# Where a bias is added: TensorE's accumulation or VectorE's passes, in a four-layer graph attention kernel

### What does this kernel compute?

```python
def _gat_layer(x, W, a_src, a_dst, b, src, dst, n_nodes):
    h = x @ W
    e = leaky_relu((h @ a_src)[src] + (h @ a_dst)[dst], 0.2)
    w = exp(e - segment_max(e, dst)[dst])
    alpha = w / segment_sum(w, dst)[dst]
    return segment_sum(h[src] * alpha[:, None], dst) + b

h = relu(_gat_layer(x, W1, ..., b1));    y = _gat_layer(h, W2, ..., b2)     # layers one, two
x = layernorm(x + y)
h = elu(gat_layer(x, W1', ..., b1', heads=8));  y = gat_layer(h, W2', ..., b2', heads=1)  # three, four
out = layernorm(x + y)
```

### What does the change do?

Product B and the fourth product (kinds K and C) get one more matmul for each half, which adds the bias: two rows of ones against a high and a low row of the bias. ACT evicts K and C as it did B. The aggregation of C adds no bias, and a C tile of one round skips it: ACT and DVE read the gathered row directly. The two rows of each bias are made by DVE in step 15 of X. The mask is stored packed, made by 51 small operations in place of 10, and the indices of layers three and four are computed in step 78 in place of step 12 of A.

```diff
-    number([it for it in every if it.kind in "XAKC"], "evac_dve")
-    number([it for it in plan.products if it.kind == "B"], "evac_act")
+    number([it for it in every if it.kind in "XA"], "evac_dve")
+    number([it for it in plan.products if it.kind in "BKC"], "evac_act")
...
-    number([it for it in every if it.kind in "BCD" or (it.kind == "A" and not it.plain)], "agg", 3)
+    number([it for it in every if it.kind in "BD" or (it.kind == "A" and not it.plain) or (it.kind == "C" and it.softens)], "agg", 3)
...
@@ tensor: product(it, half)
+                biased = it.kind in "BKC" and not it.narrow
...
+                if biased:
+                    if it is first_q["B"]:
+                        pe.wait_ge(s["b_hl"], 1)
+                    r = 0 if it.kind == "B" else 32
+                    ins = nc.tensor.matmul(ps_h[q % 2][:, half, c0:c1], ones_hl[r:r + 2, :], bias_hl[r:r + 2, half * HC + c0:half * HC + c1],
+                                           start=False, stop=True)
...
@@ scalar: evacuate(it, half)
+                if it.kind != "K" and it.tile < T2:
+                    if it.kind == "B":
+                        ins = nc.scalar.copy(e_dst8[:, it.tile - L2, :], p[:, 1, HC + 8:HC + 16])
+                    else:
+                        ins = nc.scalar.copy(e_dst4[:, it.tile - L2:it.tile - L2 + 1], p[:, 1, HC + 1:HC + 2])
...
+                n = HC + (8 if it.kind == "B" else 2)
+                nc.scalar.copy(h[:, HC:HC + n], p[:, 1, 0:n]).then_inc(s["evac_act"], 1)
...
@@ scalar: ELU
-                    else:
+                    elif it.softens:
                         act.wait_ge(s["agg"], it.no["agg"] + 1)
                         v = acc[it.buf["agg"]][:, :]
+                    else:
+                        landed(act, it)
+                        v = ring[:, it.slots[0], 0:D]
...
@@ vector: aggregate(it)
                 if it.kind == "C":
-                    if R == 1:
-                        nc.vector.tensor_tensor(o[:, :], row(0), bias[1][:, 0:D], ALU.add).then_inc(s["agg"], 1)
-                        return
...
                     link("scaled", ins)
-                    link("acc", nc.vector.tensor_tensor(o[:, :], row(0), bias[1][:, 0:D], ALU.add))
                     for r in range(1, R):
-                        ins = nc.vector.tensor_tensor(o[:, :], o[:, :], row(r), ALU.add)
+                        ins = nc.vector.tensor_tensor(o[:, :], row(0) if r == 1 else o[:, :], row(r), ALU.add)
...
@@ vector: sort_steps(g)
+                if g == 15:
+                    dve.wait_ge(s["b_in"], 32)
+                    bias_l = placed[0:34, 0:10, :].rearrange("p c a -> p (c a)")[:, 0:WW]
+                    nc.vector.tensor_copy(ones_hl[:, :], ones_f[0:34, :])
+                    link("p_dve", nc.vector.tensor_copy(bias_hl[:, :], bias_f[:, :]))
+                    link("p_dve", nc.vector.tensor_tensor(bias_l, bias_f[:, :], bias_hl[:, :].bitcast(F32), ALU.subtract))
+                    for r in (0, 32):
+                        b = bias_hl[r:r + 2, :]
+                        link("p_dve", nc.vector.tensor_scalar(b, b.bitcast(F32), ident[r:r + 2, r:r + 1], None, ALU.mult))
+                        ins = nc.vector.scalar_tensor_tensor(out=b, in0=bias_l[r:r + 2, :], scalar=ident[r:r + 2, r + 1:r + 2], in1=b.bitcast(F32),
+                                                             op0=ALU.mult, op1=ALU.add)
...
-                    for r in range(NR):
-                        ins = nc.vector.tensor_scalar(far_mask[:, :, r + 1], deg_f[:, 0:T1], float(r), -BIG, ALU.is_le, ALU.mult)
+                    for t in range(T1):
+                        m = MCOL[t] + 1
+                        ins = nc.vector.tensor_scalar(far_mask[:, m:MCOL[t + 1]], round_no[:, 0:MCOL[t + 1] - m], deg_f[:, t:t + 1], -BIG, ALU.is_ge, ALU.mult)
```

More of the change, by code:

```diff
@@ L74 @@
 NCOL = COL[NR]
+MCOL = tuple(itertools.accumulate([0] + [1 + sum(l <= t < u for l, u in SPANS) for t in range(SPANS[0][1])]))
 NTILE = 79
@@ L311, in fast_path @@
         three_halves = sb("f_three_halves", [P, 1])
-        far_mask = sb("far_mask", [P, T1, NR + 1])
+        bias_hl = sb("bias_hl", [34, WW], F32R)
+        ones_hl = sb("ones_hl", [34, P], F32R)
+        far_mask = sb("far_mask", [P, MCOL[T1]])
         pairs = sb("pairs", [P, NCOL, 2], I32)
@@ L315, in fast_path @@
         idx_h = sb("idx_h", [P, NCOL], I32)
-        far_f = sb("far_f", [P, NCOL])
-        last_f = sb("last_f", [P, NCOL])
         perm = sb("perm", [P, NTILE], I32)
@@ L367, in fast_path @@
             gap = pb("filler", [P, 4])
-            diag = pb("base_diag", [NTILE, BLK, NTILE])
-            placed = pb("placed", [P, CLS, NTILE])
+            placed = pb("placed", [P, BLK, NTILE])
+            diag = placed[0:NTILE, :, :]
             pos_f = pb("pos_f", [P, NTILE])
@@ L382, in fast_path @@
             take_i = pb("take_i", [P, NCOL], I32)
+            far_f = pb("far_f", [P, NCOL])
+            last_f = pb("last_f", [P, NCOL])
+            round_no = pb("round_no", [P, NR])
             zero_row = pb("zero_row", [1, RW])
+            bias_f = pb("bias_f", [34, WW])
         ring = sb("ring", [P, SLOTS, RW])
@@ L391, in fast_path @@
                  "p_place", "p_pos", "p_where", "p_table", "p_facts", "p_perm", "p_gsrc", "p_pair", "p_load", "p_loadf", "p_idx", "p_take",
-                 "p_rows", "p_dve", "p_viol", "p_flag", "p_far")
+                 "p_rows", "p_dve", "p_viol", "p_flag", "p_far", "b_in", "b_hl")
         s = {n: sem("f_" + n) for n in names}
@@ L442, in slots_free @@
                     eng.wait_ge(s["turned"], p.no["turn"] + 1)
+                elif p.kind == "C" and not p.softens:
+                    eng.wait_ge(s["y"], p.no["elu"] + 1)
                 else:
@@ L471, in sync_program @@
             sp.wait_ge(s["const"], 2)
-            for table, r in ((net.h1, PAD), (net.h2, PAD), (net.h3, NSRC)):
+            for table, r in ((net.h1, PAD), (net.h2, PAD)):
                 sp.dma_start(table[r:r + 1, :], zero_row[:, 0:table.shape[1]]).then_inc(s["pads"], 16)
+            for i, b in enumerate((2, 3)):
+                sp.dma_start(bias_f[32 * i:32 * i + 2, 0:D], bcast(net.b[b], 0, 2)).then_inc(s["b_in"], 16)
+            sp.wait_ge(s["b_in"], 32)
+            sp.dma_start(net.h3[NSRC:NSRC + 1, :], bias_f[0:1, 0:D + 8]).then_inc(s["pads"], 16)
             for g in range(lo_step, hi_step):
@@ L476, in sync_program @@
                 if it is not None and it.projects and not it.narrow:
-                    if it.kind == "B":
+                    if it.kind in "BKC":
                         sp.wait_ge(s["evac_act"], 2 * it.no["evac_act"] + 2)
@@ L563, in pool_program @@
             pool.wait_ge(s["ready"], 1)
+            pool.wait_ge(s["p_far"], 1)
             def gather_rows(it, table, ids, w, first_slot):
@@ L589, in pool_program @@
                         all_stored(pool, done_after["B"])
-                        pool.wait_ge(s["p_far"], 1)
                     slots_free(pool, it)
@@ L661, in evacuate @@
                 p, h = ps_h[it.buf["q"]], hrow[it.buf["q"]]
[L662 to L665, removed]
+                if it.narrow and half == 0:
                     return
@@ L672, in evacuate @@
                     return
-                if it.tile < T2:
-                    nc.scalar.copy(e_dst8[:, it.tile - L2, :], p[:, 1, HC + 8:HC + 16])
-                nc.scalar.copy(h[:, HC:D + 8], p[:, 1, 0:HC + 8]).then_inc(s["evac_act"], 1)
+                if it.kind != "K" and it.tile < T2:
[3 more added lines that the diff above has]
+                        ins = nc.scalar.copy(e_dst4[:, it.tile - L2:it.tile - L2 + 1], p[:, 1, HC + 1:HC + 2])
+                    if it.narrow:
+                        ins.then_inc(s["evac_act"], 2)
+                        return
+                n = HC + (8 if it.kind == "B" else 2)
+                nc.scalar.copy(h[:, HC:HC + n], p[:, 1, 0:n]).then_inc(s["evac_act"], 1)
             def x1_free(it):
@@ L733, in scalar_program @@
                 it = item(g - 1)
-                if it is not None and it.kind == "B" and it.projects:
+                if it is not None and it.kind in "BKC" and it.projects:
                     evacuate(it, 1)
@@ L818, in product @@
                     p = plan.products[q - 2]
-                    if p.kind == "B":
+                    if p.kind in "BKC":
                         pe.wait_ge(s["evac_act"], 2 * p.no["evac_act"] + 1 + half)
@@ L825, in product @@
                         pe.wait_ge(s["wlo"], k + 1)
-                    for a_, b_, start, stop in ((t_hi, w_hi, k == 0, False), (t_hi, w_lo, False, False), (t_lo, w_hi, False, k == KT - 1)):
+                    for a_, b_, start, stop in ((t_hi, w_hi, k == 0, False), (t_hi, w_lo, False, False), (t_lo, w_hi, False, k == KT - 1 and not biased)):
                         ins = nc.tensor.matmul(ps_h[q % 2][:, half, c0:c1], a_[q % 2][:, k, :], b_[i][:, k, half * HC + c0:half * HC + c1],
```

(34 more changed lines are left out.)

### What did one profiled run look like?

The page is one execution under the profiler, slowest core; times in us unless marked ns, Lnnn a source line. Parts: engine busy times, 40 slices in busy tenths (PEclk is TensorE's granted clock), DMA queues, the critical chain, the costliest instruction groups (busy, mean ns, idle before and its releaser), DMA issues.

```text
span 2213.6 us, 29747 instructions
## 1 busy us (share of the span) xinstructions
PE 1770.8 (80%) x10226; PEld 1747.9 (79%) x10226; DVE 1522.6 (69%) x3495; ACT 746.5 (34%) x1920; POOL 866.2 (39%) x845
## 2 busy tenths in 40 slices
PE   5889999999898999999999997997427799850000
PEld 4779999999898999999999997997427799750000
DVE  5564443333259987754268987898888889966996
ACT  1001111111111111111137774666654233344664
POOL 0007776770324442430005444333444332126673
PEclk9899999999998999999999998998668899855555
DMA  4327743444556775764258888998785555439995
GB/s 148 90 79 151 146 125 125 128 129 123 195 192 218 245 227 172 222 206 134 79 151 302 284 308 285 318 320 285 239 290 193 152 184 164 129 116 317 345 355 206
DMA packets 133161, 446.92 MB, mean 202 GB/s; under 512 B 26053, under 2 KB 26070, under 8 KB 133002
## 3 DMA queue, kind: packets, MB, share of 16 engines
q0 software_dynamic: 54944, 231.30, 33.8%
q1 hardware_dynamic: 77050, 210.90, 28.9%
q10 hardware_dynamic: 1008, 2.75, 0.3%
HBM read 299.06 MB, written 145.80 MB: 201 GB/s over the span
## 4 chain that ended last, share of the span: by engine, by line
PE 62%; DVE 22%; issue 4%; ACT 4%; DMA 3%; POOL 3%; DVEq 0%; ACTq 0%; POOLq 0%
PE psum L827 57%; DVE acc L1031 4%; PE psum L804 4%; POOL ring L568 2%; DVE acc L1029 2%; DVE st L1038 2%; DVE ring L1013 1%; DVE st L1039 1%; DVE t_lo L896 1%; DVE one_b L1124 1%; DMA ring<-h,pairs 1%; DVE hrow L913 1%; DVE xone L1057 1%; ACT xone L744 1%; DMA ring<-h,idx_h 1%
## 5 line engine op out<-in xcount | busy, mean ns | idle before, releaser
L827 PE MATMUL psum<-w_hi,t_hi 128*128 128x384 f32 (+3 forms) x2988 | 1042.0, 349 | 77.2 <-DVE t_lo L896 43.8
L827 PE MATMUL psum<-w_lo,t_hi 128*128 128x384 f32 (+3 forms) x2988 | 1025.5, 343 | 0.0
L827 PE MATMUL psum<-w_hi,t_lo 128*128 128x384 f32 (+3 forms) x2988 | 1022.7, 342 | 0.0
L827 PEld LDWEIGHTS psum<-w_hi,t_hi 128*128 128x128 f32 x2988 | 583.1, 195 | 83.0 <-DVE t_lo L896 46.2
L827 PEld LDWEIGHTS psum<-w_lo,t_hi 128*128 128x128 f32 x2988 | 583.6, 195 | 0.0
L827 PEld LDWEIGHTS psum<-w_hi,t_lo 128*128 128x128 f32 x2988 | 583.6, 195 | 0.0
L913 DVE TENSOR_TENSOR hrow<-psum,bias 128x384 f32<-128x384 f32 x382 | 210.9, 556 | 462.3 <-PE psum L827 459.6
L657 ACT ACTIVATE t_hi<-psum 128x384 fp32r<-128x384 f32 x356 | 154.9, 487 | 572.0 <-PE psum L827 547.7
L1031 DVE SCALAR_TENSOR_TENSOR acc<-ring,al,acc 128x768 f32<-128x768 f32 x219 | 223.4, 1020 | 7.7
L568 POOL DMA_INDIRECT ring<-h,pairs x180 | 189.2, 1051 | 86.9 <-issue 59.4
L653 ACT CAST t_hi<-xrow 128x768 fp32r<-128x768 f32 x79 | 66.0, 836 | 461.3 <-PE psum L827 461.3
(11 more groups left out here) (181 smaller groups left out, 1779.4 us busy)
## 6 DMA issues: line engine op xcount, KB each, us to landing
h<-hrow SPq DMA_DIRECT2D x190, 385.0 KB, 4.0
ring<-h SPq DMA_DIRECT2D x79, 385.0 KB, 6.2
xrow<-in_xt SPq DMA_DIRECT2D x76, 384.0 KB, 3.9
x<-xone SPq DMA_DIRECT2D x51, 384.0 KB, 5.6
xrow<-x SPq DMA_DIRECT2D x51, 384.0 KB, 6.4
h<-hrow SPq DMA_DIRECT2D x50, 388.0 KB, 4.9
raw<-in_L_gnn_W SPq DMA_DIRECT2D x18, 384.0 KB, 6.0
ring<-h,pairs POOLq DMA_INDIRECT x180, 6.4
```

What stands on the lines that cost most here:

```text
L827: ins = nc.tensor.matmul(ps_h[q % 2][:, half, c0:c1], a_[q % 2][:, k, :], b_[i][:, k, half * HC + c0:half * HC + c1], start=start, stop=stop)
```

### How fast was the old version?

| what | before |
|---|---|
| median of 3 runs | 2213.35 us (2211.69 to 2215.48) |
| the profiled execution, its own time | 2215.3 us |
| span of its trace | 2213.6 us |
| PE busy | 1770.8 us (80%) |
| DVE busy | 1522.6 us (69%) |
| ACT busy | 746.5 us (34%) |
| POOL busy | 866.2 us (39%) |
| HBM traffic | 201 GB/s over the span |

### What was expected?

PE was taken to bound most of X, A and B, and C where PE is full. B +14, C -4 and X +1 us gave +11 us; 3 us off for waits in B gave 2221 us, range 2204 to 2231 us.

### What happened to the run time?

Slower: a run takes 1.9% more time than it did.

| kernel | median | ratio to before, 95% interval |
|---|---|---|
| before | 2212.52 us (2211.24 to 2215.48, 4 runs) | |
| after | 2253.26 us (2252.01 to 2261.64, 4 runs) | 1.0189 [1.0175, 1.0203] |

What follows compares the result with a forecast made beforehand.

Steps and rivals of the forecast that it cites:

- The direction: Whole kernel: slower by over 0.2% at chance 0.58, within 0.2% at 0.2, faster by over 0.2% at 0.22.
- a matmul costs 0.18 us of PE's time and the two bias matmuls of a tile 0.36 us.: Price per matmul, from a wide product of B: 36 matmuls in 6.43 us, the next product beginning after 7.10 us.
- The share of B that exposes it: In B, about 40 of 50 wide products lie where PE never rests: about 14 us growth; 3 us off for waits.
- The rival that B's tiles of many rounds hide most of the matmuls: In B, DVE sets the pace of these tiles; first half of the way to 2204 us, no chance of its own.
- what the matmuls cost and what DVE gives back: In C, 32 wide products cost 11 us more and DVE's relief returns 15 us: -4 us for the stage.
- The tile of ten rounds: In C, PE stands 12.4 of 23 us; an eviction and one addition go ahead of DVE's long operations: 2 us back.
- the stretch from 1878 to 1935 us: In C, given as 1880 to 1935 us: DVE busy 51.25 of 55 us, PE stands 10.5 us; about 10 us back.
- the start of C and its tail: Both ends of stage C: DVE's relief gives back about 3 us.
- the preparation in X: In X, preparing the bias rows and the 51 mask operations may hold up PE by about 1 us.
- For D the prediction had no change: Stage D stays as it was and adds nothing to the sum.
- The strongest way in which it was thought to end otherwise: B's many-round tiles hide most matmuls and C gives back 20 us and more: near 2204 us; no chance of its own.

### Why was the prediction wrong?

The prediction was 2221 us (2204 to 2231); the kernel took 2253.26 us. The direction came out as forecast, but by luck: the kernel is slower for the part of the price that the prediction did not have. With bias matmuls over 128 rows, which cost the 0.18 us each that it used, the kernel took 2212.09 us and was no slower than before. The main cause of the slowdown: each bias matmul works on 2 of the 128 rows of TensorE's array amid matmuls over all 128, and the passage to another number of rows and back costs about 0.37 us on top of the 0.18 us of a matmul. Those over 128 rows are the same bias matmuls filled up with zeros: 41.2 us less than the changed kernel.

- **The step that failed: "a matmul costs 0.18 us of PE's time and the two bias matmuls of a tile 0.36 us."** The 0.18 us was read from 36 like matmuls in a row and used for one unlike its neighbours. In the changed kernel a wide product of B (36 matmuls and, now, two for the bias) came 8.17 us after the one before in place of 7.09, so two bias matmuls cost 1.08 us. Over 128 rows they cost 0.35 us (7.44 us apart), as the prediction had it. Over 64 rows the kernel took 2254.27 us, so both steps away from 128 rows that were tried, to 64 and to 2, cost this. Two matmuls of 2 rows in a row added just 0.18 us to a single one, so the borders cost, not the matmul. The Trainium skill, page "TensorEngine Tiling (Array Packing)", section "Key Properties", says "Mode switching requires drain", a mode being how the rows and columns of the array are divided. If a matmul over fewer rows is such a switch, which no run here shows by itself, the traces agree: the weight load that otherwise runs 0.18 us ahead of its matmul starts together with it at both borders, and three matmuls that take 0.54 us among equals take 0.93 us.

- **The share of B that exposes it.** The prediction let about 40 of B's 50 wide products lie open, took 14 us, and then 3 us off. Between the kernel without bias matmuls and the one with 128 rows, B grew by 516.5 - 508.1 = 8.4 us of 50 x 0.35 = 17.5 us: rather half than four fifths. With 2 rows B took 542.6 us in the profiled execution, 34.5 us more than with none, of 50 x 1.08 = 54 us. So this term was too large as a share and too small by the price; at the true price an exposure of 40 products would have forecast 43 us in B. The rival that B's tiles of many rounds hide most of the matmuls held in part: B hid about half of their time at 0.18 us each, and a third at 0.54 us. Which tiles did so was not isolated.

- **C: what the matmuls cost and what DVE gives back.** The prediction had 11 us of cost and 15 us of return. Without the bias matmuls C took 277.3 us against 292.0 us before, a return of 14.7 us: right, and in about the places forecast. The tile of ten rounds gave 1.2 us (forecast 2), the stretch from 1878 to 1935 us 8.2 us (forecast 10), the start of C and its tail 4.4 us (forecast 3), and some 1 us came in between. The return is a fifth of the 69 us of DVE work taken out (34.5 us of evictions and 34.3 us of bias additions in the trace before); the rest lay beside a full PE. The matmuls added 7.0 us in C over 128 rows, not 11, and 28.0 us over 2 rows. So C as a whole took 7.7 us less than before with bias matmuls over 128 rows (forecast 4 us less), and 13.3 us more with those over 2.

- **X, A and D.** The prediction gave 1 us for the preparation in X. The first eviction of B lies 3.2 us later in the trace after than in the one before, but in the four further traces with such a preparation it lies between 1.5 us later and 4.9 us earlier. So what the preparation costs is not told apart from scatter between executions. For D the prediction had no change. From PE's last piece to the end it is 247.3 to 248.2 us in all five traces in which ACT evicts the fourth product, against 251.3 us before, 3 to 4 us less. Why was not isolated.

- **The range.** Its upper bound, 2231 us, came from the same 0.18 us. The strongest way in which it was thought to end otherwise was a larger return from DVE, near 2204 us; the return was as forecast. No rival in it doubted the price of the matmul, which is where it failed: 166 matmuls at 0.18 us are 30 us in full exposure, at 0.54 us 90 us. Measured, they cost 15.4 us over 128 rows (2212.09 - 2196.72) and 56.5 us over 2 rows.

All else in the change saves 15.4 us: with the bias matmuls left out the kernel took 2196.72 us against 2212.09 us. The matmuls over 128 rows use up just that, and over 2 rows nearly four times that.

### What carries over to other kernels?

Before you price a matmul by its neighbours' interval, look whether it takes as many rows of the array as they do: here one of 2 or of 64 rows amid ones of 128 cost 0.54 us, and one of 128 rows, mostly zeros, 0.18 us. If small ones are needed, either fill them up with zero rows or put them side by side, since two in a row pay the borders once. And work taken from an engine returns only what the fuller engine waited for it: 69 us of DVE work gave 15 us in the stage.

### What did the runs show of the hardware?

- A bias matmul over 64 rows costs the same as one over 2: 2254.27 and 2253.26 us for the kernel, gaps of 0.27 and 0.20 us (64 rows) and 0.27 and 0.19 us (2 rows) in the weight loads before and behind it. The profile puts these gaps down to "issue", not to another engine: 42.6 us before the 166 loads with 2 rows, 43.2 us with 64, none with 128. In a list of who waited for whom they come far down, so the spacing of the matmuls is what shows their price.
- Part of the cost shows in the pieces behind the bias matmul: the six transposes behind a bias matmul took 0.80 us in the chain in place of 0.66 us, and the 18 matmuls behind another 3.36 us in place of 3.15 us with 128 rows. The bias matmul's own piece of the chain, 0.37 us, is less than its whole cost of about 0.54 us.
